# Linear attention: a weight block's split, the row statistics and the row normalisation each moved to a later place in the batch

### Which function is being tuned?

```python
xn = layernorm(x)                                   # x: 8 x 512 x 256
# linear attention, 16 heads of 64
q, k, v = (split_heads(xn @ W) for W in (Wq, Wk, Wv))
qf, kf = relu(q @ proj) + 1e-6, relu(k @ proj) + 1e-6
kv, k_sum = kf.T @ v, kf.sum(rows)                  # per batch and head
lin = ((qf @ kv) / (qf @ k_sum + 1e-6)) @ Wo + bo
# softmax attention, then a mixture of 4 experts (top 2), hidden 768
y = xn + softmax_attention(rmsnorm(xn, g1))
moe = sum_e comb_e * ((silu(r @ w1[e]) * (r @ w3[e])) @ w2[e]),  r = rmsnorm(y, g2)
out = x + lin + y + moe
```

### What was edited?

ACT's first weight block of a batch moves from behind row block 0 to behind row block 1. On Pool, its low part moves behind the low parts of the first two query pairs, and the power of the statistics moves behind the second weight block. DVE takes the next rows' statistics after the last key bank instead of after row block 1, and normalises those rows after the second query bank instead of after the last key bank.

```diff
@@ act_part
                 if j == 0 and not first(b):
                     act_rd(act, b - 1)
-                if j in (0, 2):
-                    act_unit(act, 4 * b + j // 2)
+                if j in (1, 2):
+                    act_unit(act, 4 * b + j - 1)
@@ dve_part
-                if n is not None and j in (1, 3):
-                    (dve_stats, dve_xn)[j // 2](dve, n)
                 if n is None and j == 0:
                     dve_tables(dve)
+            if n is not None:
+                dve_stats(dve, n)
             dve_logits(dve, b)
@@
             query(1)
             if n is None:
                 dve_weigh(dve)
+            else:
+                dve_xn(dve, n)
             if not first(b):
                 dve_z(dve, b - 1, 1)
@@ pool_part
             if n is not None:
                 pool_load(pool, n)
+            if not first(b):
+                pool_low(pool, b - 1, range(2))
             pool_unit(pool, 4 * b)
             if not first(b):
-                pool_low(pool, b - 1, range(5))
+                pool_low(pool, b - 1, range(2, NP_))
+            pool_unit(pool, 4 * b + 1)
             if n is not None:
                 pool_norm(pool, n)
-            if not first(b):
-                pool_low(pool, b - 1, range(5, NP_))
-            pool_unit(pool, 4 * b + 1)
             if not first(b):
                 pool_z(pool, b - 1)
```

### What did one profiled run look like?

One profiled execution on the slowest core, in us unless ns is written; L12 is line 12 of the kernel. 1 busy time (PEld: TensorE's weight loads), 2 busy tenths in 40 slices (PEclk: granted clock), 3 DMA queues, 4 the chain that ended last, 5 costly groups with the idle time before them and its releaser, 6 DMA issues. The chain is left out here.

```text
span 1579.6 us, 27491 instructions
## 1 busy us (share of the span) xinstructions
PE 1444.9 (91%) x9864; PEld 1154.1 (73%) x9864; DVE 923.5 (58%) x2445; ACT 616.1 (39%) x1266; POOL 431.1 (27%) x336
## 2 busy tenths in 40 slices
PE   4789999999998699899998999876999999999997
PEld 4566666676654478687786887765888888888886
DVE  5787777778751666667666766783333333333332
ACT  5135554554566133333334223111333333333332
POOL 2310011011001324425245333112333333333332
PEclk8989999999999799999999999978999999999999
DMA  4935435523730533534434412305722222222222
GB/s 138 232 56 109 87 56 102 107 59 67 156 115 14 173 125 107 157 94 137 140 94 137 111 64 60 117 31 183 245 41 34 42 34 41 35 41 35 41 35 28
DMA packets 97282, 145.30 MB, mean 92 GB/s; under 512 B 12048, under 2 KB 63376, under 8 KB 95872
## 3 DMA queue, kind: packets, MB, share of 16 engines
q1 hardware_dynamic: 77328, 109.71, 26.2%
q0 software_dynamic: 19824, 33.83, 11.2%
HBM read 83.56 MB, written 59.38 MB: 90 GB/s over the span
## 5 line engine op out<-in xcount | busy, mean ns | idle before, releaser
L1923 PE MATMUL ps<-W,xT 128*128 x1206 | 318.9, 400 | 1.1 <-DMA W<-w_scratch 1.1
L575 ACT ACTIVATE prob<-ps 128x512 f32<-128x512 f32 x320 | 188.5, 601 | 169.9 <-PE ps L497 166.5
L2019 DVE TENSOR_TENSOR h<-sl,ps 128x256 f32<-128x256 f32 x201 | 84.8, 422 | 277.1 <-ACT sl L1989 277.1
L1923 PEld LDWEIGHTS ps<-W,xT 128*128 128x128 f32 x1206 | 214.4, 190 | 36.4 <-issue 1.5
L1898 POOL DMA_INDIRECT out<-yo,qs x67 | 106.3, 1587 | 300.0 <-ACT yo L2001 280.5
L463 PE MATMUL ps<-kp,qs 128*128 128x512 f32 (+3 forms) x512 | 171.2, 384 | 9.0 <-DVE maxs L665 7.4
L1989 ACT ACTIVATE sl<-ps 128x256 f32<-128x256 f32 x201 | 77.6, 386 | 242.8 <-PE ps L1923 242.8
L665 DVE CUSTOM_DVE_ANT_0 ps<-ps,causal 128x512 f32<-128x512 f32 (+1 forms) x256 | 156.2, 641 | 24.1 <-PE ps L463 23.2
L463 PEld LDWEIGHTS ps<-kp,qs 128*128 128x128 f32 x512 | 90.8, 197 | 65.9 <-issue 25.3
L491 PE MATMUL ps<-qs,kp 128*128 128x512 f32 (+3 forms) x512 | 137.4, 334 | 1.4 <-DMA qs<-negT 1.4
L105 PE MATMUL ps<-W,hT 128*128 x402 | 129.7, 323 | 0.0
(11 more groups left out here) (244 smaller groups left out, 3261.5 us busy)
## 6 DMA issues: line engine op xcount, KB each, us to landing
W<-w_scratch SPq DMA_DIRECT2D x72, 256.0 KB, 5.8
qs<-qk_scratch SPq DMA_DIRECT2D x96, 128.0 KB
rt<-in_L_ffn_w SPq DMA_DIRECT2D x24, 384.0 KB, 3.7
w_scratch<-whi SPq DMA_DIRECT2D x24, 384.0 KB, 2.5
w_scratch<-wlo SPq DMA_DIRECT2D x24, 384.0 KB, 2.7
qk_scratch<-qk SPq DMA_DIRECT2D x16, 512.0 KB, 5.5
kp<-qk_scratch SPq DMA_DIRECT2D x96, 64.0 KB
x_sb<-in_L_attn_x POOLq DMA_DIRECT2D x8, 512.0 KB, 4.6
```

Source lines behind the costliest of these rows:

```text
L575: nc.scalar.activation(o, w, ACT.Exp, scale=HD ** -0.5).then_inc(exp_done, 1)
L1923: last = nc.tensor.matmul(ps[:, HB + s % 3, :], l, r, start=(n == 0), stop=(n == 5))
L2019: nc.vector.tensor_tensor(h32[s % 2], sl[s % 2], ps[:, HB + s % 3, 256:512], ALU.mult).then_inc(h_ready, 1)
```

### What were the times without the change?

| what | before |
|---|---|
| median of 3 runs | 1580.85 us |
| profiled execution, its span | 1581.42 us, 1579.6 us |
| PE busy | 1444.9 us (91%) |
| DVE busy | 923.5 us (58%) |
| ACT busy | 616.1 us (39%) |
| POOL busy | 431.1 us (27%) |
| linear stage's matmuls run from | 534.7 us |

### What was predicted before the run?

TensorE was taken as the bound, stopping only where a PSUM bank is not emptied in time. The terms, -11 for pauses, -5 for slower clock, +2.5 and +2 given back, made -11.5 us, so 1569.3 us, range 1563 to 1577.5.

### Did it help?

New time over old: 0.9883, so faster.

The kernel after took 1564.72 us (median of 4 runs, 1562.82 to 1566.94) against 1582.44 us for the kernel before in the same comparison (also 4 runs): a ratio of 0.9883, 95% interval 0.9868 to 0.9899, 17.7 us less. The forecast was 11.5 us less.

The account below looks back on a forecast made before the run.

Parts of the forecast that it names:

- The pauses: First key unit of row block 2, batches 2 to 5: TensorE's waits for ACT's value copies go, 11.05 us removed.
- The slower clock behind them: Matmuls behind the stops: time lost at a granted clock of 0.50 goes, 4 to 6 us, taken as 5.
- 2.5 us given back by a late second load: After row block 2: second block's load leaves later, ACT may wait, last low parts come late; 0.5 us on five batches.
- 2 us lost in batch 0 to the statistics on DVE: Batch 0, where TensorE waits on DVE's sums: statistics of about 2 us come in front of them, 2 us more.
- The normalisation is free in later batches: Later batches, on DVE: the normalisation falls into 5.06 us in which DVE idles, so it costs nothing.
- The strongest way to the other side: Behind row block 2: load some 3 us late holds ACT, delaying output, five times 3.5 us; 1584 us; chance of slower 0.04.

### Why was the prediction right, and which of its steps missed?

The main cause: ACT works in program order, and in front of its copies of row block 1's values stood a weight block whose load had not landed. In batch 5 ACT idled 6.63 us for that load and then spent 1.8 us on the block. TensorE had to stand still, as the next keys needed the bank in which those values sat: 11.05 us of pauses over batches 2 to 5, and 6.83 us more because the matmuls behind the pauses ran at the slower clock. With the weight block moved alone, on ACT and Pool, the kernel took 1566.04 us, ratio 0.9891 against 0.9883 for the full change. With the block left in its place and only its loads left out it took 1565.06 us, ratio 0.9878. So the work in that place cost nothing that these runs could tell, once no load held it up.

How the late load became a pause can be read in batch 5. Timeline of PE in the kernel before:

```profile
853.67 0.40 PE L107 MATMUL ps<-WV,xnT 128*128 128x512 f32 x1
853.91 0.39 PE L1053 MATMUL ps<-rdT,SEL 128*128 128x512 f32 x1
```

TensorE ran until 854.30 us and stood still for the 2.61 us behind that, while the load had landed at 854.11. So the pause was filled by ACT's two passes over the block, one cast and the copy: the late landing had pushed ACT's work to where TensorE had to wait for it.

- **The pauses, 11.05 us removed: right.** The waits for the values fell from 16.8 us in nine to 5.5 us in five. The five left stand in front of row block 1 and belong to another block. Two readings beside this step were not exact. The stop was said to recur in every batch with weight blocks; batches 0 and 1 had none, and the sum rightly counted four. And TensorE's data were said to have long been there when ACT's idle time ended at 854.11 us. The first of the two value units was done 1.7 us earlier, the second only at 854.07 us.
- **The slower clock behind them, put at 5 us: under-sized, it was 6.8.** It had been estimated from one 5 us stretch at 0.50 behind the first stop, but that window ended before the clock rose again: batch 2's matmuls took 61.63 us against 58.60 after, 3.0 us and not 2.5. Batches 4 and 5 paid 1.7 and 1.8 us, batch 3 almost nothing. The length of a pause alone did not tell its price: batches 3 and 5 had the same 2.61 us. With only the DVE half of the change the four pauses had other lengths, and the matmuls of the four batches took 6.5 us longer than after the full change. At 0.50 TensorE has the lower of its two levels, 1.2 GHz. The Trainium skill, page "TensorE: Matmul & The Clock Gate", section "Terms", prices such a stretch as its time times the share of clock pulses withheld, half at this level. The trace agrees: by that rule a mean granted clock of 0.95 over the 65.65 us of batch 2 makes an estimate of 3.3 us, and the busy time rose by 3.0.
- **2.5 us given back by a late second load: did not come.** The step had the second block's load leave later against TensorE, with ACT perhaps waiting for it, and the last low parts late for the output. The first half of that was so: in batch 5 the load left 1.3 us behind TensorE's start on row block 2 before (858.21 against 856.91 us), and 4.6 us behind it after (847.08 against 842.52). The wait was not. Timeline of SP, kernel after, batch 5:

```profile
847.08 0.49 SPq L1288 DMA_DIRECT2D rt<-in_L_ffn_w  x1
```

and of ACT:

```profile
850.24 0.59 ACT L1216 COPY va<-ps 128x512 f32<-128x512 f32 x1
850.79 0.94 ACT L1264 ACTIVATE whi<-rt,g2c 128x768 fp32r<-128x768 f32 x1
```

  ACT starts 3.7 us after the issue without idle time; in batch 2 it idled 0.17 us for this load. On the profile's page of the kernel after, 3.7 us is the median from issue to landing of these loads, so it lands with next to nothing to spare. The first block's load is slower: in the kernel before, ACT idled until it landed 5.8 to 6.6 us after its issue in batches 1 to 5 (848.35 to 854.11 us in batch 5). A second load as slow as that would have held ACT up. Each of the five slow ones left 0.5 us behind the issue of the next rows' load of 512 KB; whether that load made them slow was not tried. The low parts came in time too: TensorE's list of waits names none for them.
- **2 us lost in batch 0 to the statistics on DVE: did not come, it was 0.1 us** (49.48 us from its first value copy to the next batch's before, 49.62 after). The step added the statistics to DVE's work in front of the sums that TensorE waits for. But the 1.97 us of statistics took the place, behind the last key bank, from which the normalisation (1.95 us) had moved. What came closer to the sums was the normalisation, 1.38 us, and there DVE was waiting for a load, before and after. DVE's timeline before:

```profile
571.43 1.23 DVE L1349 TENSOR_TENSOR r<-r,xn 128x1024 f32<-128x1024 f32 x1 [2.75 <-DMA r<-y_scratch]
```

  and after:

```profile
573.59 1.23 DVE L1349 TENSOR_TENSOR r<-r,xn 128x1024 f32<-128x1024 f32 x1 [1.50 <-DMA r<-y_scratch]
```

  DVE's idle time for that load shrank by 1.25 us, and TensorE's wait was 2.07 us before and 2.15 us after.
- **The normalisation is free in later batches: right.** In batch 5 it ran in 1.37 us, and DVE still had 3.77 us of idle time behind it. With the statistics, the normalisation and the power moved and the weight block left where it was, the kernel took 1581.28 us, ratio 0.9987 (0.9974 to 1.0).
- **The strongest way to the other side**, ACT held behind row block 2 by a late load, 1584 us: it did not happen, as the second load landed within 3.7 us. Pool's new order made no difference: with Pool's block ahead of all low parts again the kernel took 1565.83 us, ratio 0.9883.

So the steps that gain were right, one of them too small, and the two that give back missed. The gain was 17.7 us and not 11.5 because one term was 1.8 us too small and the two terms given back, 4.5 us together, were nearly nothing.

### What carries over to other kernels?

In a queue that runs in order, look for an instruction that waits on a load in front of one that frees a bank for the bottleneck; the move that pays is the one that puts the load's wait behind the bank, and the work itself may cost nothing where it stands once its load is in time. Price a pause of TensorE as the pause and the slower clock that may follow it, read from the busy time of the same matmuls in a batch with the pause and one without, not from one short window. A cost that is to be given back needs the same care as a gain: check what the engine waits for at that spot before adding work to it.

### What did the runs show of the hardware?

- Pauses of 2.61 us had different prices: one batch ran on at full clock, another lost 1.8 us more. Over eight pauses of 1.67 to 3.40 us in two kernels the clock's share was 0.2, about 1.7 or about 3 us, and made up 6.83 of the 17.88 us that the change saved.
- The same DVE operation, the scaling of 256 numbers per row, took 410 ns in the median and up to 1940 ns. The four of batch 5 took 3.88 us before, beside Pool's operations, and 1.37 us after, when Pool had nothing to do. Before, the second of them began about 0.1 us behind the start of one of Pool's low parts (1337 ns) and took 1368 ns; the third began about 0.1 us behind the start of Pool's weight block (1892 ns) and took 1934 ns. The Trainium skill, page "SBUF — State Buffer", section "Who interferes with whom", says that such an operation and one of GpSimd can want the same ports, and that the second then waits for the first to end. The trace agrees: each of the two ended about 0.1 us behind Pool's operation. In this kernel the 2.5 us per batch won on DVE brought nothing that the comparison could tell from no change, since DVE was not what TensorE waited for.
